# An audio tower on eight cores: the causal mask of every second head moved from TensorE to VectorE

## The edit

Heads 1 and 3 of each group of four get no mask matmul in `scores`. VectorE masks them in `maxima`: instead of one reduction over 375 columns there are two instructions (`tensor_tensor_reduce`), of 125 and 250 columns, that read the scores from PSUM, add a bf16 mask from SBUF, write the sum as bf16 to `masked` (which nothing reads) and keep the maximum. The mask is turned once by TensorE (`mask_turn`) and copied to SBUF (`later_keep`). The `logits` side keeps its mask matmul for all heads.

Transfers of 100 or 125 rows become two, of 96 and 4, or of 112 and 13. The loads of wqk and bqk go from SyncE to ScalarE's queue, those of the lookup tables and b2 from ScalarE to SyncE, ahead of W2 and W1; VectorE takes the cast of W2 after the copy of the projected weights (`mel_qkv_keep`), no longer before it. The register that says whether more steps of the lookup are needed is loaded earlier. All tables of places are new; only a few of them are shown.

```diff
-PE_QKV = 7
-PE_BASE = 37
+PE_QKV = 6
+PE_BASE = 43
+PE_MASK = 11
...
-DVE_QKV = 9
-DVE_LOOKUP = (8, 12, 14, 17, 19, 21, 23, 25)
+DVE_LATER = 13
+DVE_QKV = 11
+DVE_LOOKUP = (16, 20, 21, 22, 24, 25, 27, 29)
...
-SP_WEIGHTS = (0, 1, 2)
+SP_WEIGHTS = (0, 1, 2, 3)
...
+FRAMES_EVEN = FRAME // 16 * 16
+TB_EVEN = TB // 16 * 16
...
+DVE_MASKED = (1, 3)
...
+        later = sb("later", [TB, 2 * TB], BF16)
+        masked = [sb(f"masked{p}", [TB, TRI], BF16) for p in range(2)]
...
             def load_frames(r):
 
-                sp.dma_start(frames[r][:], a["frames"][r]).then_inc(frames_in[r], 16)
+                even = slice(0, FRAMES_EVEN)
+                sp.dma_start(frames[even, r, :], a["frames"][r, even]).then_inc(frames_in[r], 16)
+
+            def load_frames_rest(first, last, done):
+
+                rest = slice(FRAMES_EVEN, FRAME)
+                sp.dma_start(frames[rest, first:last, :],
+                             a["frames"][first:last, rest].rearrange("r p n -> p r n")
+                             ).then_inc(done, 16)
 
             load_frames(0)
+            load_frames_rest(0, 1, frames_in[0])
             sp.wait_ge(weights_padded, 1)
             bring(mel_t[:, 0:MELS], "mel_t", mel_in)
             load_frames(1)
-            bring(wqk[:], "wqk", wqk_in)
-            bring(bqk_in[:], "bqk", wqk_in)
+            load_frames_rest(1, ROWS, frames_rest_in)
             bring(wv[:], "wv_t", wv_in)
-            for r in range(2, 4):
+            for rows in (slice(0, TB_EVEN), slice(TB_EVEN, TB)):
+                sp.dma_start(later_keys_f[rows, :], a["later_keys_t"][rows]).then_inc(causal_in, 16)
+            for r in range(2, ROWS):
                 load_frames(r)
-            bring(later_keys_f[:], "later_keys_t", causal_in)
-            for r in range(4, ROWS):
-                load_frames(r)
 
             def bring_weights(stage):
 
                 if stage == 0:
+                    for dst, src in ((lut_i[:], a["lut"].to_broadcast([128, CODES])),
+                                     (steps[:], a["steps"]), (b1_i[:], a["b1"]),
+                                     (b2[0:TB_EVEN], a["b2"].to_broadcast([TB_EVEN, D])),
+                                     (b2[TB_EVEN:TB], a["b2"].to_broadcast([TB - TB_EVEN, D]))):
+                        sp.dma_start(dst, src).then_inc(lookup_in, 16)
+                elif stage == 1:
                     bring(w2_i[:], "w2_t", w2_in)
-                elif stage == 1:
+                elif stage == 2:
                     bring(w1_i[:], "w1_t", w1_in)
                 else:
...
                 if r == LAST:
+                    more_steps.append(load_more_steps(sp))
                     sp.wait_ge(result_half, 1)
-                    sp.dma_start(out[r, 0], result[:, r, 0]).then_inc(result_out, 16)
+                    for rows in (slice(0, TB_EVEN), slice(TB_EVEN, TB)):
+                        sp.dma_start(out[r, 0, rows], result[rows, r, 0]).then_inc(result_out, 16)
                     sp.wait_ge(result_ready, ROWS)
-                    sp.dma_start(out[r, 1], result[:, r, 1]).then_inc(result_out, 16)
+                    sp.dma_start(out[r, 1, 0:TB_EVEN], result[0:TB_EVEN, r, 1]
+                                 ).then_inc(result_out, 16)
                 else:
                     sp.wait_ge(result_ready, r + 1)
-                    sp.dma_start(out[r].rearrange("b p f -> p b f"), result[:, r]
-                                 ).then_inc(result_out, 16)
+                    for rows in (slice(0, TB_EVEN), slice(TB_EVEN, TB)):
+                        sp.dma_start(out[r, :, rows].rearrange("b p f -> p b f"), result[rows, r]
+                                     ).then_inc(result_out, 16)
 
...
+            def mask_turn():
+
+                pe.wait_ge(pool_casts, 1)
+                pe.wait_ge(mel_qkv_ready, 1)
+                mm(back_ps[0:TB, 0, 0:TB], later_keys_t[:, 0:TB], ident_b[0:TB, 0:TB],
+                   start=True, stop=True).then_inc(mask_turned, 1)
...
                 mm(bank[:, TB:TRI], q_rows[:, TB:NT], k_rows, start=True, stop=False,
                    skip_group_check=True)
-                mm(bank[:, 0:TB], q_rows[:, 0:TB], k_rows[:, 0:TB], start=False, stop=False,
-                   skip_group_check=True)
+                plain = h % GROUP in DVE_MASKED
+                last = mm(bank[:, 0:TB], q_rows[:, 0:TB], k_rows[:, 0:TB], start=False, stop=plain,
+                          skip_group_check=True)
+                if plain:
+                    last.then_inc(scores_done, 1)
                 if n == 0:
                     pe.wait_ge(pool_casts, 1)
+                if h % GROUP in DVE_MASKED:
+                    return
                 own = bank[:, 0:4 * TB].rearrange("p (half two k) -> p half two k", half=2, two=2)[:, :, 0]
                 mm(own, later_keys_t[:, 0:TB], ident_b[0:TB, 0:TB].unsqueeze(1).to_broadcast(
                     [TB, BLOCKS, TB]), start=False, stop=True, skip_group_check=True).then_inc(scores_done, 1)
...
-            pe.wait_ge(result_ready, ROWS)
-            if_more_steps(pe, rest_pass)
+            if_more_steps(pe, more_steps[0], rest_pass)
 
 
         @block.scalar
         def _(act):
-
-            def load_lookup():
-
-                for dst, src in ((lut_i[:], a["lut"].to_broadcast([128, CODES])),
-                                 (steps[:], a["steps"]), (b1_i[:], a["b1"]),
-                                 (b2[:], a["b2"].to_broadcast([TB, D]))):
-                    act.dma_start(dst, src).then_inc(lookup_in, 16)
 
             act.dma_start(fourier[:], a["fourier"]).then_inc(fourier_in, 16)
             act.dma_start(embed_w[:], a["embed_w"]).then_inc(embed_in, 16)
             act.dma_start(ident[:], a["identity"]).then_inc(ident_in, 16)
+            act.dma_start(wqk[:], a["wqk"]).then_inc(wqk_in, 16)
+            act.dma_start(bqk_in[:], a["bqk"]).then_inc(wqk_in, 16)
...
+            act.wait_ge(result_ready, ROWS)
+            act.dma_start(out[LAST, 1, TB_EVEN:TB], result[TB_EVEN:TB, LAST, 1]
+                          ).then_inc(result_out, 16)
...
+            def later_keep():
+
+                dve.wait_ge(mask_turned, 1)
+                dve.wait_ge(later_padded, 1)
+                v.tensor_copy(later[:, TB:2 * TB], back_ps[0:TB, 0, 0:TB]).then_inc(later_ready, 1)
...
-                v.tensor_reduce(peak[G % 2][:, j, :],
-                                score_ps[0:TB, n % 2, 0:TRI].rearrange("p (s k) -> p s k", k=TB),
-                                AX, ALU.max).then_inc(max_ready, 1)
+                if j not in DVE_MASKED:
+                    v.tensor_reduce(peak[G % 2][:, j, :],
+                                    score_ps[0:TB, n % 2, 0:TRI].rearrange("p (s k) -> p s k", k=TB),
+                                    AX, ALU.max).then_inc(max_ready, 1)
+                    return
+                if n >= 2:
+                    dve.wait_ge(max_ready, n - 1)
+                for b, keys_of in enumerate((slice(0, TB), slice(TB, TRI))):
+                    last = v.tensor_tensor_reduce(
+                        masked[n % 2][:, keys_of], score_ps[0:TB, n % 2, keys_of],
+                        later[:, TB - b * TB:2 * TB], 1.0, MASKED, ALU.add, ALU.max,
+                        accum_out=peak[G % 2][:, j, b:b + 1])
+                last.then_inc(max_ready, 1)
...
+            v.memset(later[:, 0:TB], 0.0)
+            for p in range(2):
+                last = v.memset(peak[p][:], MASKED)
+            last.then_inc(later_padded, 1)
```

More of the change, by code:

```diff
@@ L160 @@
[L160 to L163, removed]
-SP_WEIGHTS = (0, 1, 2)
-SP_END = 51
+PE_MEL_TURN = 3
+PE_QKV = 6
+PE_BASE = 43
+PE_MASK = 11
+PE_TURN = (8, 26, 38, 49, 95, 138, 185, 236)
+PE_PROJECT = (12, 15, 19, 29, 31, 33, 40, 42, 46, 52, 57, 63, 102, 107, 115, 144, 148, 153, 192,
+    196, 205, 241, 245, 250)
+PE_VALUES = (22, 23, 35, 36, 47, 48, 68, 69, 121, 124, 171, 173, 213, 214, 272, 273)
@@ new lines @@
+PE_SCORES = (44, 45, 50, 51, 53, 54, 55, 58, 59, 62, 64, 66, 74, 75, 78, 80, 84, 85, 88, 90, 96,
[4 rows of a table added]
+PE_SHIFT = (56, 70, 79, 89, 101, 117, 131, 149, 164, 180, 197, 210, 226, 238, 251, 262, 284, 296,
+    312, 323, 335, 352, 359, 368)
+PE_LOGITS = (60, 61, 65, 67, 72, 73, 76, 77, 82, 83, 86, 87, 92, 93, 97, 98, 105, 106, 109, 111,
[4 rows of a table added]
+PE_MIX = (71, 81, 91, 118, 129, 134, 155, 176, 181, 219, 227, 232, 255, 274, 278, 303, 307, 313,
+    347, 351, 362, 374, 382, 387)
+PE_BACK = (94, 99, 139, 143, 188, 195, 235, 240, 281, 286, 317, 321, 365, 369, 389, 390)
@@ new lines @@
+PE_TURN2 = (104, 152, 208, 254, 291, 336, 373, 392)
+PE_OUT = (112, 113, 158, 159, 220, 221, 258, 260, 295, 297, 342, 343, 377, 378, 394, 395)
+PE_CODES = (130, 175, 237, 275, 332, 363, 388, 399)
+PE_FFN1 = (137, 142, 147, 178, 182, 189, 244, 249, 259, 285, 298, 304, 338, 345, 348, 367, 372, 379,
+    391, 393, 396, 400, 401, 402)
+PE_FFN2 = (165, 166, 199, 200, 266, 267, 325, 326, 357, 358, 385, 386, 397, 398, 403, 404)
```

(91 more changed lines are left out.)

93 lines of the change are left out of this document (13 added, 80 removed), and 32 rows, old and new, of tables (ACT_EXP, DVE_MAXIMA, PE_LOGITS, PE_SCORES).

## The program it belongs to

```python
window = 0.54 - 0.46 * cos(2 * pi * arange(100) / 99)
fft = rfft(frames * window)                      # frames: 64 x 250 x 100
mel = einsum('bnf,mf->bnm', fft.real ** 2 + fft.imag ** 2, mel_filters)
h = (log(mel + 1e-6) @ dct.T) @ w_proj + b_proj  # 64 x 250 x 192

x = layernorm(h)
q, k, v = (split_heads(x @ w.T + b) for w, b in ((wq, bq), (wk, bk), (wv, bv)))
logits = einsum('bhtd,bhsd->bhts', q, k) / sqrt(16)
logits = where(tril(ones((250, 250), bool)), logits, finfo.min)
h = h + merge_heads(softmax(logits) @ v) @ wo.T

c = clip(round(layernorm(h) / 0.02), -128, 127).astype(int32)   # 192 wide
g = clip(round((c @ W1.T + b1) * M1) - 10, -128, 127)           # 768 wide
h = h + (gelu_lut[g + 128] + 120) @ W2.T * (S_G_OUT * W2_S) + b2
```

## Where the time went without the edit

| what | value |
|---|---|
| median of 3 runs | 203.69 us (203.27 to 203.96) |
| profiled execution, its own time | 203.09 us |
| its span on the slowest core (core 0) | 201.2 us |
| PE busy | 182.6 us, 91% |
| ScalarE (ACT) busy | 128.8 us, 64% |
| VectorE (DVE) busy | 124.1 us, 62% |
| GpSimd (POOL) busy | 79.4 us, 39% |
| chain that ended last | PE 47%, ACT 14%, DVE 11%, issue 8%, POOL 8%, DMA 6% |

### Profiler output for the unedited kernel

One profiled execution on the slowest core, in us unless ns is written; L12 is line 12 of the kernel. 1 busy time (PEld: TensorE's weight loads), 2 busy tenths in 40 slices (PEclk: granted clock), 3 DMA queues, 4 the chain that ended last, 5 costly groups with the idle time before them and its releaser, 6 DMA issues.

```text
span 201.2 us, 4676 instructions; the slowest of 8 cores (199.6 to 201.2 us)
## 1 busy us (share of the span) xinstructions
PE 182.6 (91%) x1597; PEld 141.6 (70%) x1597; DVE 124.1 (62%) x349; ACT 128.8 (64%) x282; POOL 79.4 (39%) x212
## 2 busy tenths in 40 slices
PE   6999888699789999999999999999999999989770
PEld 2647565588458977878887887778879879766450
DVE  7432879966109685465877665847468767625630
ACT  3213699537894888776858967879776676661220
POOL 5130592967234591124742155425513313301310
PEclk9999999958999999999999999999999999999996
DMA  5862033773666758452144311453346201001011
GB/s 116 192 187 106 3 77 82 185 197 76 141 185 183 179 116 204 101 167 65 40 129 128 101 41 39 119 158 112 86 95 176 69 3 30 12 0 41 0 41 42
DMA packets 15728, 20.25 MB, mean 101 GB/s; under 512 B 3295, under 2 KB 15383, under 8 KB 15703
## 3 DMA queue, kind: packets, MB, share of 16 engines
q1 hardware_dynamic: 14859, 19.62, 37.6%
q10 hardware_dynamic: 844, 0.32, 0.7%
HBM read 12.24 MB, written 7.68 MB: 99 GB/s over the span
## 4 chain that ended last, share of the span: by engine, by line
PE 47%; ACT 14%; DVE 11%; issue 8%; POOL 8%; DMA 6%; SPq 3%; POOLq 0%; ACTq 0%; DVEq 0%
DMA w_i<-in_w_t 6%; PE back_ps L811 6%; ACT queries L1039 5%; PE logits_ps L738 5%; PE score_ps L697 4%; PE back_ps L845 4%; PE score_ps L704 4%; PE back_ps L856 4%; PE logits_ps L740 3%; ACT probs L1050 3%; PE front_ps L677 3%; PE mix_ps L769 2%; PE mix_ps L783 2%; PE score_ps L699 2%; SPq L471 2%
## 5 line engine op out<-in xcount | busy, mean ns | idle before, releaser
L1382 DVE TENSOR_REDUCE peak<-score_ps 125x3 f32<-125x375 f32 x96 | 50.5, 543 | 23.5 <-PE score_ps L704 21.5
L1050 ACT ACTIVATE probs<-logits_ps 125x375 f32<-125x375 f32 x96 | 42.6, 487 | 8.4 <-PE logits_ps L742 7.7
L738 PE MATMUL logits_ps<-later_keys_t,ident_b 125*125 125x250 bf16 x96 | 27.5, 287 | 3.5 <-ACT probs L1050 1.7
L697 PE MATMUL score_ps<-keys,queries 96*125 96x250 bf16 x96 | 27.7, 289 | 0.0
L1039 ACT COPY queries<-logits_ps 12x1000 bf16<-12x1000 bf16 x24 | 23.6, 985 | 6.2 <-PE logits_ps L718 5.2
L704 PE MATMUL score_ps<-ident_b,later_keys_t 125*125 125x250 bf16 x96 | 27.4, 285 | 0.0
L740 PE MATMUL logits_ps<-queries,keys 108*125 108x250 bf16 x96 | 26.1, 272 | 0.0
L699 PE MATMUL score_ps<-keys,queries 96*125 96x125 bf16 x96 | 21.6, 225 | 0.0
L738 PEld LDWEIGHTS logits_ps<-later_keys_t,ident_b 125*125 125x125 bf16 x96 | 12.9, 135 | 12.0 <-ACT queries L1039 6.2
L742 PE MATMUL logits_ps<-queries,keys 108*125 108x125 bf16 x96 | 20.9, 218 | 0.0
L1160 POOL TENSOR_TENSOR left<-whole,parts 128x250 f32<-128x250 f32 x24 | 15.6, 653 | 11.2 <-ACT parts L1018 11.1
(11 more groups left out here) (160 smaller groups left out, 393.8 us busy)
## 6 DMA issues: line engine op xcount, KB each, us to landing
parts_kept<-parts SPq DMA_DIRECT2D x32, 187.5 KB, 4.0
queries<-parts_kept SPq DMA_DIRECT2D x48, 93.8 KB, 2.2
keys<-parts_kept SPq DMA_DIRECT2D x24, 125.0 KB, 2.6
keys<-parts_kept SPq DMA_DIRECT2D x24, 62.5 KB, 2.4
out<-result SPq DMA_DIRECT2D x7, 187.5 KB
w_i<-in_w_t SPq DMA_DIRECT2D x2, 576.0 KB, 13.0
frames<-in_frames SPq DMA_DIRECT2D x8, 97.7 KB
wqk<-in_wqk SPq DMA_DIRECT2D x1, 288.0 KB, 3.3
```

The costliest lines, as they stand in the source:

```text
L697: mm(bank[:, TB:TRI], q_rows[:, TB:NT], k_rows, start=True, stop=False, skip_group_check=True)
L738: mm(bank[:, 0:NT], ident_b[0:TB, 0:TB], later_keys_t[:], start=True, stop=False, skip_group_check=True)
L1050: nc.scalar.activation(probs[G % 2][:, j, :], logits_ps[0:TB, m % 2, 0:TRI], ACT.Exp, scale=HD ** -0.5).then_inc(exp_done, 1)
L1382: v.tensor_reduce(peak[G % 2][:, j, :], score_ps[0:TB, n % 2, 0:TRI].rearrange("p (s k) -> p s k", k=TB), AX, ALU.max).then_inc(max_ready, 1)
```

## Expected

The prediction took TensorE to set the pace between start-up and tail. It summed 8 us from mask matmuls, 2 us from the start-up and a few tenths from the tail to about 10 us: 193.5 us, range 188.5 to 199.5 us.

## On the chip

The kernel now needs 4.2% less time.

| what | before | after |
|---|---|---|
| median (runs) | 203.50 us (203.27 to 203.96, 4) | 194.77 us (193.80 to 196.27, 4) |
| ratio to before, 95% interval | 1 | 0.9575 (0.9508 to 0.9642) |
| profiled execution, its own time | 203.09 us | 196.27 us |
| its span, slowest core | 201.2 us (core 0) | 194.5 us (core 7) |
| PE, DVE, ACT, POOL busy | 182.6, 124.1, 128.8, 79.4 us | 177.0, 130.4, 127.7, 79.3 us |

What follows compares the result with a forecast made beforehand.

Steps and rivals of the forecast that it cites:

- the mask matmuls: Term for TensorE in `scores`: of 13.7 us removed, 8 us kept, the rest becoming waits for exponentials and maxima.
- the start-up: Term for the weight copy no longer waiting for the load of W2 (12.51 us): 2 us counted.
- the tail: Term for the end of the kernel: earlier register load and split store worth a few tenths of a us at most.
- A removed matmul of 285 ns saves 285 ns: Step for TensorE in `scores`: 48 of 96 mask matmuls removed at 285 ns each, 13.7 us.
- What comes off TensorE comes off the time: Step between start-up and tail: TensorE's saving shortens the time until another engine or the latency between engines takes over.
- The price on VectorE: Step for the two add-and-max instructions: 289 and 417 ns, 0.16 us more per head, 8 us over 48 heads.
- The feared slow way: Rival in `maxima`: add-and-max 0.6 us more per head than estimated, VectorE passes TensorE, near 208 us; slower given 0.06.

## Review

### Why the time was right and most of the reasons were not

The prediction was 193.5 us (188.5 to 199.5) and the time 194.8 us. The sum was 8 us from the mask matmuls, 2 us from the start-up and a few tenths from the tail. The measured shares are nearly the reverse, and that the total came out near was luck: 7 us too much for the matmuls stood against 5 to 6 us too little for the start-up, the order of work and the tail.

**Main cause.** The gain comes from the start-up and the order of work built on it, not from the mask. With only the new tables of places (the order of each engine's work) the kernel before took 200.3 us (0.9859 of its time), with the new queues and order of the loads too 197.1 us (0.9683), with split transfers and early register loads besides 196.0 us (0.9619), and with the masks moved as well 194.8 us (0.9575). In shares of 203.4 us: 2.9, 3.6, 1.3 and 0.9 us. Taken by the middle core of each execution and not the slowest, they are 3.7, 2.1, 2.5 and 0.9 us: the mask is the smallest either way, and the split among the other three is known to about a microsecond and a half. The key to the first share is a single place, VectorE's cast of W2. With it ahead of the copy of the projected weights, as in the kernel before, the complete change took 199.4 us, 4.6 us more, and the kernel with the new tables of places and nothing else 204.5 us in place of 200.3, no gain at all.

**A removed matmul of 285 ns saves 285 ns: this step failed.** The prediction took 48 matmuls at 285 ns, 13.7 us, off TensorE and kept 8 us of them. Matmuls overlap. In the timeline of TensorE before, on core 0, they are drawn 0.27 us long and start 0.11 us apart, or 0.05 us behind one of 125 columns:

```profile
120.72 0.27 PE L697 MATMUL score_ps<-keys,queries 96*125 96x250 bf16 x1
120.83 0.22 PE L699 MATMUL score_ps<-keys,queries 96*125 96x125 bf16 x1
120.89 0.27 PE L704 MATMUL score_ps<-ident_b,later_keys_t 125*125 125x250 bf16 x1
121.31 0.32 PE L738 MATMUL logits_ps<-later_keys_t,ident_b 125*125 125x250 bf16 x1
121.47 0.27 PE L740 MATMUL logits_ps<-queries,keys 108*125 108x250 bf16 x1
121.58 0.22 PE L742 MATMUL logits_ps<-queries,keys 108*125 108x125 bf16 x1
121.63 0.27 PE L738 MATMUL logits_ps<-later_keys_t,ident_b 125*125 125x250 bf16 x1
```

The mask matmul (L704) is worth the 0.11 us that its 250 columns take, so 48 of them 5.3 us and not 13.7. The Trainium skill, "TensorE: Matmul & The Clock Gate", section "Back-to-back issue gap", gives the isolated gap as the columns at 2.4 GHz plus about 2.5 ns, an estimate of 107 ns for 250 columns; the trace agrees with 0.11 us. For a stream in which every matmul has its own weight load, as here, the same section gives about 81 ns at 128 columns; here 125 columns took 0.05 to 0.06 us, and the measurement decides.

**"What comes off TensorE comes off the time" failed too.** It rested on TensorE being busy 96 to 98% of the stage. In the rows above, L738 starts 0.42 us behind L704, where 0.11 would do: TensorE stands still for 0.31 us. But L704 is drawn until 121.16, so the profile counts only 0.15 us as idle. A stop of up to 0.16 us behind such a matmul counts as busy. With the masks moved and nothing else, the stage from 60 to 160 us of core 0 lost 36 matmuls, 4.0 us of columns, and 1.1 us of busy time (97.28 to 96.15 us); the stretch between the exponentials stayed at 129.0 us against 128.9. The 5.3 us turned into stops of TensorE. Its waits for ScalarE's shift rows grew from 6.2 to 7.3 us and those for VectorE's maxima from 1.2 to 2.7 us, 2.6 us together; the rest lies in gaps that no wait shows. With the new order 1.6 us are kept between the exponentials (122.0 to 122.1 us on every core with the masks on TensorE, 120.3 to 120.4 us on seven of eight with them moved), and 0.9 us of the whole time, where the intervals overlap. The Trainium skill, "Perfetto Trace Analysis", section "Identifying the Most-Contended Engine", says that matmul busy time is a poor measure of how close a kernel is to its limit because matmuls are pipelined; this trace agrees, with 97% busy before and a kernel 8.7 us faster at 98%.

**The price on VectorE was put too high.** 289 and 417 ns were estimated for the two instructions, and they measured 282 and 415 ns. But they overlap too, so their durations do not add up to the 0.16 us more per head that was predicted. On core 0 of the kernel after, a masked head and the plain reduction behind it:

```profile
100.70 0.28 DVE L1444 CUSTOM_DVE_ANT_0 masked<-score_ps,later 125x125 bf16<-125x125 f32 x1
100.90 0.08 DVE L1444 DVE_READ_ACCUMULATOR2_ANT peak<- 125x1 f32 x1
100.90 0.41 DVE L1444 CUSTOM_DVE_ANT_0 masked<-score_ps,later 125x250 bf16<-125x250 f32 x1
101.24 0.08 DVE L1444 DVE_READ_ACCUMULATOR2_ANT peak<- 125x1 f32 x1
101.24 0.54 DVE L1437 TENSOR_REDUCE peak<-score_ps 125x3 f32<-125x375 f32 x1
```

The read of the first accumulator (82 ns) starts together with the second instruction, and the masked head takes 0.62 us from first start to last end, 0.08 us more than a reduction. Over the 48 heads VectorE's busy time on core 0 rose by 3.7 us in the old order of work (124.1 to 127.8 us) and by 2.8 us in the new one (128.0 to 130.8 us), not by 8. The Trainium skill, "VectorE: DVE Perf Modes", section "Two Vector instructions with no wait between them", counts an operation that writes out its accumulator as two instructions; the trace shows the second. The feared slow way, 0.6 us more than that a head and 208 us, did not come.

**The start-up was named and mis-sized.** The wait of the weight copy for the load of W2 (12.5 us) stood at the head of the chain that ended last, and removing it was put at 2 us. With that wait put back alone, the changed kernel took 4.6 us more. And it works in another way than was thought: the first exponential is not earlier (49.4 us against 48.8), but the first to the last take 120.4 instead of 128.9 us. Most of that is the new order's work: with the new tables of places alone TensorE ran nearly the same matmuls between the exponentials (1296 before, 1295 then, on core 1) in 122.1 us, idle for 1.4 us instead of 5.3. The price stands ahead of the first exponential, which came at 55.4 us where the new places met the old cast of W2. The late cast and the new loads win that back. In the new order the first exponential follows the first scaled spectrum (the first clip's input to the projections) by 33 to 34 us, whatever held that spectrum up: with the cast of W2 first the spectrum came at 18.9 us and the exponential at 52.9, in the changed kernel at 15.7 and 49.4. In the old order the late cast brought the spectrum 3.2 us forward and the exponential 0.9 us, and the time fell by 1.1 us. The load order, which was given nothing, brought 3.6 us more on top of the new places (1.5 us in the profiled execution, 2.1 us by the middle core). GpSimd's cast of the mask had waited for its load until 15.4 us, with the first clip's normalisation behind it; with the new load order it ran at 9.2 us, and the first scaled spectrum went from 17.7 to 16.2 us (core 1).

**TensorE's clock** adds scatter to these times. On core 7 of the changed kernel, the slowest, TensorE was busy 4.86 of the 7.40 us up to 35.4 us, then the granted clock was 0.50 (1.2 GHz) until 42.2 us, with TensorE busy all the time, and the distance from spectrum to exponential was 36.4 us instead of 33.6. The kernel is timed by its slowest core, so such a stretch moves the time by itself, and a difference of a microsecond between two kernels can be of this kind.

**The places were left out of the sum.** That every engine's order of work was new had no term in the prediction. It is where the gain was, together with the loads.

**The tail** was put at a few tenths. The runs show about 1 to 1.6 us for the early register load and up to 1.1 us for the splits, both with overlapping intervals: larger than forecast and not settled.

What is still open: which of the many places take TensorE's stops out of the stretch between the exponentials (128.9 to 122.0 us), what ends the stops that are left, and how the 1.3 to 2.5 us of split transfers and early register loads divide. A reduction over unmasked scores, which would price VectorE's part by itself, was not tried.

### What to carry to other kernels

Price a matmul that is to be removed by the distance to the next start, not by its drawn duration, and ask which engine's result the freed time would wait for: a TensorE that is 97% busy in the profile may still stand still often enough to swallow the saving. In a kernel with a fixed order on every engine, look in the start-up for an instruction that waits on a transfer which what stands behind it does not need (here the cast of W2 ahead of the weight copy, and the cast of the mask ahead of the normalisation); the first of these was worth 4.6 us, where 2 had been expected. Judge such a move together with the order that uses it: the late cast of W2 alone brought 1.1 us, the new order without it nothing, both 2.9 us. And do not add up durations on VectorE either where two instructions stand back to back: look at the starts.

### What the runs showed of the hardware

- A matmul of 250 bf16 columns is drawn 0.27 us long, starts 0.11 us ahead of the next, and so hides a stop of 0.16 us. Moving 36 of them out of 100 us took 1.1 us off the busy time.
- VectorE's add-and-max on fp32 scores in PSUM with a bf16 mask in SBUF took 282 ns for 125 columns and 415 ns for 250. The 82 ns read of the first accumulator starts together with the next instruction, 0.20 us behind the start of the first, so the pair took 0.62 us from first start to last end where the plain reduction of 375 columns took 0.54.
- Stores of 125 rows kept 30 to 33% of the DMA engines busy at first; stores of 112 and 13 rows up to 58%. The Trainium skill, "DMA: Bandwidth & Descriptors", section "Why a DMA increments its semaphore by 16 and not by 1", says that a transfer spreads over the largest number of engines up to 16 that divides the row count, an estimate of 5 engines of 16 (31%) for 125 rows; the trace agrees. Stages of core 0 around the last stores, before and after (DMA share is the last but one number):

```profile
196.00:196.50 0.50, 0.00 (x0) 0.00 (x0) 0.00 (x0) 0.00 (x0) 0.00 (x0) 1.00 0.30 75
196.50:197.00 0.50, 0.00 (x0) 0.00 (x0) 0.00 (x0) 0.00 (x0) 0.00 (x0) 1.00 0.32 95
```

```profile
188.00:188.50 0.50, 0.00 (x0) 0.00 (x0) 0.00 (x0) 0.00 (x0) 0.00 (x0) 1.00 0.58 163
```
